# Column copies for one or one and a half of the sixteen gathers of a block

## What was changed

The node table is also kept feature-major in SBUF (`columns`: 64 partitions, one 4-byte column per node), drawn in the setup and in each node stage by a turn on TensorE and copies on ScalarE. The last 128 edges of a block (of one half, or of both in every other block of `edge1` and `edge2`) are no longer gathered: ScalarE and VectorE copy one column per edge, 64 x 4 bytes, at an address loaded into a register. `PICKS` splits them between the engines: ScalarE has 96 of 128 in `edge0`, 64 and 160 (of 128 and 256) in `edge1`, 64 and 128 in `edge2`, 80 of 128 in `edge3`; VectorE has the rest. Per two blocks 30, 29, 29 and 30 gathers stay of 32. SyncE issues the stores in place of ScalarE, one block late. The sequence of each engine is rewritten: the sum that takes no gathered rows is begun a block ahead, and the edge features of `edge0` take 8 products a block in place of 16.

```diff
+TAIL = P
+FIRST = 32896
+COPIED = {0: (1, 1), 1: (1, 2), 2: (1, 2), 3: (1, 1)}
+PICKS = {0: ((64, 96, 96), (64, 96, 96)), 1: ((32, 64, 64), (48, 112, 160)), 2: ((64, 64, 64), (128, 128, 128)), 3: ((48, 80, 80), (48, 80, 80))}
...
-        def gather(g, table, idx, s):
+        def gather(g, table, idx, s, copied):
             for j in range(T):
                 for half in range(2):
+                    if j < T - 1 or half >= copied:
                         nc.gpsimd.indirect_dma_start(...)
...
+        def load_names(sp, names, b, s, copied):
+            for half in range(copied):
+                sp.dma_start(names[:, half * TAIL:(half + 1) * TAIL],
+                             where_d[bass.ds(b[half], BK)][BK - TAIL:BK].rearrange("(o e) -> o e", o=1)).then_inc(s, 16)
...
+        def pick(engine, copy, picked, names, lo, hi):
+            to = picked[:].bitcast(U8)
+            for k in range(lo, hi, 32):
+                _, places = nc.values_load_multi_w_load_instructions(
+                    names[0:1, k:min(k + 32, hi)], engines=(engine,), min_val=FIRST, max_val=FIRST + 4 * (N - 1), ...)
+                for i, place in enumerate(places):
+                    half, e = divmod(k + i, TAIL)
+                    last = copy(to[half * F:(half + 1) * F, 4 * e:4 * e + 4], column_bytes[:, bass.ds(place - FIRST, 4)])
+            return last
...
+        def turn_tail(out, g, picked, copied, start):
+            if copied == 1:
+                nc.tensor.matmul(out, g[:, (T - 1) * P:T * P], ident[:], start=start, stop=False, skip_group_check=True)
+            return nc.tensor.matmul(out, ident[:], picked[:], start=start and copied == 2, stop=True, skip_group_check=True)
...
 # edge1; the other edge stages alike
                         def load(it, par):
...
-                            load_rows(sp, idx[par], src, rows, idx_in[par], 1)
+                            load_names(sp, names[par], rows, names_in[par], COP[par])
+                            wait_reuse(sp, gathered[par], it * GOT[par])
+                            load_tailed(sp, idx[par], src, rows, idx_in[par], COP[par])
...
-                        rounds(sp, load)
+                        def step(it, par):
+                            ahead_by(load, it, par, 2)
+                            ahead_by(store, it, par, -1)
+                        blocks(step, sp)
...
-                        staggered(pe, turn_in, turn_out)
+                        def step(it, par):
+                            ahead_by(turn_in, it, par, 0)
+                            ahead_by(turn_own, it, par, 1)
+                            ahead_by(multiply, it, par, 0)
+                            ahead_by(turn_out, it, par, 0)
+                        blocks(step, pe)
...
+                        def step(it, par):                      # ScalarE
+                            ahead_by(relu, it, par, 0)
+                            ahead_by(pick_first, it, par, 2)
+                            ahead_by(give, it, par, 0)
+                            ahead_by(pick_second, it, par, 2)
+                            ahead_by(pick_third, it, par, 1)
+                        blocks(step, act)
...
-                        rounds(dve, both)
+                        def step(it, par):                      # VectorE
+                            ahead_by(add, it, par, 0)
+                            ahead_by(fill, it, par, 1)
+                            ahead_by(scan, it, par, 0)
+                            ahead_by(copies, it, par, 2)
+                        blocks(step, dve)
...
-    nc = bacc.Bacc("TRN2", target_bir_lowering=False, num_devices=1, dynamic_dma_scratch_size=65536)
+    nc = bacc.Bacc("TRN2", target_bir_lowering=False, num_devices=1, dynamic_dma_scratch_size=32768)
```

More of the change, by code:

```diff
@@ L26 @@
 I32 = mybir.dt.int32
+U8 = mybir.dt.uint8
 AX = mybir.AxisListType.X
@@ L136, in dma_pair @@
             return [root.enter_context(nc.semaphore(f"{name}{i}")) for i in range(2)]
+        wide = sb("wide", [P, N])
+        columns = wide[0:F, :]
+        column_bytes = columns.bitcast(U8)
         X = sb("X", [NP, NT, F])
@@ L152, in gnn_kernel @@
         eps = sb("eps", [P, 1])
[L155 to L249, removed]
@@ L302, in load_mask, with load_tailed @@
                 sp.dma_start(buf[half * F:(half + 1) * F, :], row.partition_broadcast(F)).then_inc(s, 16)
-        def gather(g, table, idx, s):
+        def load_tailed(sp, buf, array, b, s, first):
+            for half in range(2):
+                rows = array[bass.ds(b[half], BK)]
+                cols = half * T
+                sp.dma_start(buf[:, cols:cols + 4], rows[0:HALF].rearrange("(p j) -> p j", j=4)).then_inc(s, 16)
+                sp.dma_start(buf[:, cols + 4:cols + 7], rows[HALF:BK - TAIL].rearrange("(p j) -> p j", j=3)).then_inc(s, 16)
+                if half >= first:
+                    sp.dma_start(buf[:, cols + 7:cols + 8], rows[BK - TAIL:BK].rearrange("(p o) -> p o", o=1)
+                                 ).then_inc(s, 16)
@@ L311, in gnn_kernel, with got_of @@
-        GOT = 2 * T * 16
-        def store_rows(act, buf, to, b, s, cols):
+                    if j < T - 1 or half >= copied:
+                        nc.gpsimd.indirect_dma_start(
+                            g[:, j * P + half * F:j * P + (half + 1) * F], None, table,
+                            IND(ap=idx[:, half * T + j:half * T + j + 1], axis=0)).then_inc(s, 16)
+        def got_of(layer):
+            return [(2 * T - copied) * 16 for copied in COPIED[layer]]
+        def pick(engine, copy, picked, names, lo, hi):
+            to = picked[:].bitcast(U8)
+            for k in range(lo, hi, 32):
+                _, places = nc.values_load_multi_w_load_instructions(
+                    names[0:1, k:min(k + 32, hi)], engines=(engine,), min_val=FIRST, max_val=FIRST + 4 * (N - 1),
+                    skip_runtime_bounds_check_because="they are four times the number of a node, plus FIRST")
+                for i, place in enumerate(places):
+                    half, e = divmod(k + i, TAIL)
+                    last = copy(to[half * F:(half + 1) * F, 4 * e:4 * e + 4], column_bytes[:, bass.ds(place - FIRST, 4)])
+            return last
@@ new lines, in pick_act, with pick_dve, parts_of, ahead_by @@
+        def pick_act(picked, names, lo, hi):
+            return pick(mybir.EngineType.Activation, nc.scalar.copy, picked, names, lo, hi)
+        def pick_dve(picked, names, layer, par):
+            return pick(mybir.EngineType.DVE, same_values, picked, names, PICKS[layer][par][2], COPIED[layer][par] * TAIL)
+        def parts_of(layer, par):
+            first, second, third = PICKS[layer][par]
+            return 1 + (second > first) + (third > second)
+        def ahead_by(fn, it, par, k):
+            if isinstance(it, int):
+                if 0 <= 2 * it + par + k < NB:
+                    fn((2 * it + par + k) // 2, (par + k) % 2)
+            else:
+                turn = (par + k) // 2
+                fn(it + turn if turn else it, (par + k) % 2)
@@ new lines, in blocks, with tail_order, blank @@
+        def blocks(step, eng):
+            for b in range(-2, 2):
+                step(b // 2, b % 2)
+            with eng.Fori(1, NIT - 1) as it:
+                step(it, 0)
+                step(it, 1)
+            for b in range(NB - 2, NB + 1):
+                step(b // 2, b % 2)
+        def tail_order(t):
+            return t[:, 0:HALF - TAIL].rearrange("f (p j) -> f j p", j=3)
+        def blank(dve, g, picked, layer, s):
+            for i in range(2):
+                if COPIED[layer][i] == 1:
+                    nc.vector.memset(g[i][:, (T - 1) * P:(T - 1) * P + F], 0.0).then_inc(s, 1)
+                    nc.vector.memset(picked[i][F:P, :], 0.0).then_inc(s, 1)
@@ new lines, in blanks, with column_view @@
+        def blanks(layer):
+            return 2 * sum(c == 1 for c in COPIED[layer])
+        def turn_tail(out, g, picked, copied, start):
+            if copied == 1:
+                nc.tensor.matmul(out, g[:, (T - 1) * P:T * P], ident[:], start=start, stop=False, skip_group_check=True)
+            return nc.tensor.matmul(out, ident[:], picked[:], start=start and copied == 2, stop=True, skip_group_check=True)
+        def column_view(c, a):
+            t = columns.rearrange("f (p c i a) -> f a c i p", c=NC, i=NPR, a=2)
+            return t[:, a, bass.ds(c, 1), :, :]
@@ L362, in edge0 @@
                     "counts_read", "counts_stored"))
-                s_num = ctx.sem("e0_numbers")
+                s_num, s_blank, act_picks, dve_picks = (ctx.sem(f"e0_{n}") for n in (
+                    "numbers", "blanked", "act_picks_begun", "dve_picks_begun"))
+                names_in, picked_act, picked_dve = (ctx.pair(f"e0_{n}") for n in ("names_in", "picked_act", "picked_dve"))
+                COP, GOT = COPIED[0], got_of(0)
                 gathered = dma_pair("e0_gathered")
@@ L370, in edge0 @@
```

(153 more changed lines are left out.)

405 lines of the change are left out of this document (311 added, 94 removed).

## What the kernel has to compute

```python
h = maximum(layernorm(x), 0)                                   # before every layer
# layer 0: sum of relu(h[src] + edge_attr_10 @ W_edge + b), then an MLP and batch norm
# layer 1: segment_max(relu([h[dst], h[src] - h[dst]] @ W1 + b1) @ W2 + b2, dst)
# layer 2: segment_sum((h @ W.T + b) * out_deg**-0.5 [src], dst) * in_deg**-0.5
# layer 3: m = relu(h[src] + edge_attr_64) + eps
#          a = exp(m - segment_max(m)[dst]); a / segment_sum(a); segment_sum(m * a), then an MLP
x = x + layer(h)                                               # after every layer
```

## Baseline

| | |
|---|---|
| time, median of 3 | 16755.17 us |
| profiled execution: own time, span of its trace | 16755.38 us, 16753.7 us |
| GpSimd (POOL) busy | 12358.2 us, 74% |
| VectorE (DVE) busy | 6802.5 us, 41% |
| TensorE (PE) busy | 6564.9 us, 39% |
| ScalarE (ACT) busy | 2370.5 us, 14% |
| indirect gathers | 12,544, 16 in each of 784 blocks |
| mean busy share of the DMA engines in 40 slices | 2 to 5 tenths |

### Profiler output for the unedited kernel

One profiled execution on the slowest core, in us unless ns is written; L12 is line 12 of the kernel. 1 busy time (PEld: TensorE's weight loads), 2 busy tenths in 40 slices (PEclk: granted clock), 3 DMA queues, 4 the chain that ended last, 5 costly groups with the idle time before them and its releaser, 6 DMA issues. The chain is left out here.

```text
span 16753.7 us, 144683 instructions
## 1 busy us (share of the span) xinstructions
PE 6564.9 (39%) x36852; PEld 5710.0 (34%) x36852; DVE 6802.5 (41%) x7639; ACT 2370.5 (14%) x4095; POOL 12358.2 (74%) x13058
## 2 busy tenths in 40 slices
PE   4666666665333333333311111111113333343434
PEld 4566556664222222222211111111113333333333
DVE  5555555554333333333321111111125666666665
ACT  1111111111111111111100000000002222222222
POOL 6777777776677777777777777777777777777775
PEclk7766677666666666666655555555556666666666
DMA  3333333332344444444322222222225555555552
GB/s 98 97 97 97 97 97 97 97 97 64 83 106 106 106 106 106 106 106 106 87 58 66 66 66 66 66 66 66 66 56 135 145 145 145 145 145 145 145 145 84
DMA packets 2538218, 1664.67 MB, mean 99 GB/s; under 512 B 1744493, under 2 KB 2045976, under 8 KB 2538054
## 3 DMA queue, kind: packets, MB, share of 16 engines
q1 hardware_dynamic: 1666054, 616.14, 15.0%
q0 software_dynamic: 417408, 431.46, 14.6%
q10 hardware_dynamic: 454720, 616.68, 10.3%
HBM read 919.51 MB, written 743.50 MB: 99 GB/s over the span
## 5 line engine op out<-in xcount | busy, mean ns | idle before, releaser
L307 POOL DMA_INDIRECT e_g<-table,e_idx x9408 | 8876.2, 943 | 2937.1 <-issue 2840.7
L307 POOL DMA_INDIRECT e_g<-table,e_sd x3136 | 2962.5, 945 | 1037.7 <-issue 939.3
L825 PE MATMUL e_zT<-ident,e_g 128*128 128x128 f32 x3136 | 900.2, 384 | 2541.3 <-DMA e_g<-table,e_idx 2541.3
L328 DVE TENSOR_TENSOR_SCAN e_R<-e_same,e_R,e_gT 128x512 f32<-128x512 bf16 x392 | 501.8, 1280 | 3420.7 <-PE e_gT L738 3400.2
L535 DVE TENSOR_TENSOR e_hot_low<-e_numbers,e_low 128x1024 bf16<-128x1024 f32 x784 | 956.6, 1220 | 1749.3 <-PE e_cnt L441 1731.5
L738 PE MATMUL e_gT<-ident,e_g 128*128 128x128 f32 x1568 | 385.9, 428 | 3220.8 <-DMA e_g<-table,e_idx 3220.8
L825 PEld LDWEIGHTS e_zT<-ident,e_g 128*128 128x128 f32 x3136 | 735.4, 289 | 2578.5 <-DMA e_g<-table,e_idx 2347.5
L684 DVE TENSOR_TENSOR_SCAN e_R<-e_reset,e_R,e_zW 128x512 f32<-128x512 bf16 x392 | 501.7, 1280 | 2650.3 <-PE e_zW L641 2623.1
L738 PEld LDWEIGHTS e_gT<-ident,e_g 128*128 128x128 f32 x1568 | 307.5, 224 | 3292.1 <-DMA e_g<-table,e_idx 3292.1
L460 PE MATMUL e_zT<-e_eaT,e_wpad 80*128 80x128 f32 x6272 | 1411.1, 369 | 0.0
L959 ACT COPY e_o<-e_oT 128x512 f32<-128x512 f32 x784 | 458.6, 586 | 6684.2 <-PE e_oT L950 6681.7
(11 more groups left out here) (233 smaller groups left out, 10482.2 us busy)
## 6 DMA issues: line engine op xcount, KB each, us to landing
stream<-e_o ACTq DMA_DIRECT2D x1176, 256.0 KB, 3.7
e_same<-same_d SPq DMA_DIRECT2D x1568, 128.0 KB, 3.2
stream<-e_o ACTq DMA_DIRECT2D x392, 512.0 KB
e_g<-table,e_idx POOLq DMA_INDIRECT x9408, 2.5
own_at_start<-e_zero SPq DMA_DIRECT2D x196, 512.0 KB
e_own<-own_at_start SPq DMA_DIRECT2D x784, 128.0 KB
e_eh<-in_edge_attr SPq DMA_DIRECT2D x784, 128.0 KB
maxes<-e_max ACTq DMA_DIRECT2D x196, 512.0 KB
```

What stands on the lines that cost most here:

```text
L307: nc.gpsimd.indirect_dma_start(g[:, j * P + half * F:j * P + (half + 1) * F], None, table, IND(ap=idx[:, half * T + j:half * T + j + 1], a ...
L825: nc.tensor.matmul(in_order(zT[q])[:, jj, :], g[par][:, j * P:(j + 1) * P], ident[:], start=True, stop=False)
```

## Timing with the edit

Change in run time: -3.1%.

The kernel after takes 16,237.74 us (median of 4 runs, 16,235.27 to 16,243.65) against 16,755.39 us before on the same chip: a ratio of 0.9691, 95% interval 0.9675 to 0.9708. That is 518 us faster where about 1,165 us were forecast. The profiled execution's span is 16,235.6 us.

The account below looks back on a forecast made before the run. GpSimd's gathers were taken to bound the edge stages, with the copies fitting on ScalarE and VectorE. 16755 - 1223 (980 gathers fewer) + 50 (columns, stage starts) = 15,582 us; predicted 15,590 us, range 15,500 to 15,950.

Parts of the forecast that it names:

- GpSimd bounds the edge stages, and a gather costs 1.25 us: Edge stages: 12,544 gathers at 1.248 us each make 15,655 us; 980 gathers fewer remove 1,223 us.
- A copy with its register load costs 100 to 150 ns: Column copies on ScalarE and VectorE: estimated cost of one copy on either engine, 100 to 150 ns.
- VectorE's smallest instruction: Profile before, VectorE: smallest instructions read as 154 ns, set beside 132 ns of room per copy in edge3.
- The copies fit in the time left on each engine, so GpSimd sets the pace: Edge stages: room per ScalarE copy 167 ns (edge0, edge3), 142 ns (edge1), per VectorE copy 132 ns (edge3).
- that fits nearly everywhere: Edge stages: copies at 100 to 150 ns fit the room left on ScalarE and VectorE nearly everywhere.
- the tightest: edge3: least room for the copies, 167 ns on ScalarE and 132 ns on VectorE; engines also wait for each other.
- 50 us for drawing the columns and for the stages' starts: Outside the gathers: 50 us added to the forecast time for drawing columns and starting stages.
- The way to the other side, ScalarE at 216 ns a copy: Edge stages: copies not overlapped, ScalarE sets the pace, kernel about 19,600 us; chance of slower 0.11.
- the sum of 15,582 us: Whole kernel: 16755 - 1223 + 50 = 15,582 us, from time before, gathers removed, and columns with stage starts.

## Review

### Why the prediction was right in its direction and wrong in its size

The main cause of the measured outcome: fewer gathers on GpSimd made the kernel 518 us faster, not about 1,165, because the rewritten order of the work and the stores on the engines made loops of waits longer than the gathers that remain. Two of the four edge stages fell short by 678 us together. The order is shown to hold all 394 us in `edge3` and about half of the 284 us in `edge1`.

- **GpSimd bounds the edge stages, and a gather costs 1.25 us.** Right where the pace stayed with GpSimd: `edge0` and `edge2` fell by 251.5 and 365.5 us, where 196 and 294 gathers fewer make 245 and 367.
- **A copy with its register load costs 100 to 150 ns.** About in the range on ScalarE, in it or below on VectorE, over all stages: ScalarE was busy for 7,398.9 us and idle ahead of copies for 3,221.7 us, so 98 to 141 ns for each of 75,264; VectorE 3,887.7 and 1,745.5 us, 77 to 112 ns for each of 50,176. The Trainium skill's "Perfetto Trace Analysis", section "Optimizing Scalar/DVE Operations", puts the overhead that keeps an engine busy at about 93 ns on ScalarE and 60 ns on VectorE for SBUF, with a profiled latency of about twice that. The trace agrees for ScalarE (98 ns from copy to copy, 189 ns duration) and stands above it for VectorE (77 and 193 ns). The 154 ns read as VectorE's smallest instruction before was not the smallest, a memset of 128 x 1 took 59 ns; no term of the sum hangs on it.
- **The copies fit in the time left on each engine, so GpSimd sets the pace.** This step ("that fits nearly everywhere") failed. It compared the room on each engine with the work put there, as if each could do its work at any time. There was room; what the sum left out was the order, which the same change had rewritten, and the waits between engines that follow from it.
- **`edge3`, 394 us short, slower than before by 149 us.** The prediction called this stage the tightest, as its engines wait for each other, but priced only the copies. With half of the copies left out the stage stayed at 4,052.8 us; with only SyncE's stores put ahead of its loads it fell from 4,050.3 to 3,653.1 us, all copies kept. The stores had been moved to the queue of the loads, behind a mask load that waits for VectorE's last scan, and VectorE's next block waits for the store of the maxima: 4.1 us of idle time in each block, where it was 1.8 us before. The prediction did not price the moved stores at all.
- **`edge1`, 284 us short.** VectorE's 96 copies stand ahead of a sum that ScalarE waits for, and ScalarE's last 48 ahead of a turn on TensorE that VectorE waits for. With these 48 done a step earlier, and no copy less on either engine, the stage took 3,654.1 us; it had taken 3,813.2 us, and 3,803.5 us with only `edge3` changed. With 32 of VectorE's copies left out it ran at the gathers' pace, 3,529.3 us, with ScalarE's load unchanged; whether order alone would give these last 125 us is not shown. Issuing the gathers' indices earlier took 27 us off, though the profile named them as GpSimd's releaser.
- **50 us for drawing the columns and for the stages' starts.** No row stood behind this term; all that is not an edge stage grew by 33 us.
- **The way to the other side, ScalarE at 216 ns a copy.** It did not come about: 98 ns from copy to copy.

With SyncE's stores put ahead of its loads in `edge3` and ScalarE's last 48 copies a step earlier in `edge1` the kernel took 15,673 us, 91 us above the sum of 15,582 us. `edge1` alone was still 125 us above the 3,529.3 us of the gathers' pace; the other terms came out a little under the sum.

### What to carry to other kernels

When work is taken off the engine that sets the pace, the room on the other engines is only half of the check. Follow each loop as well: for every in-order queue, write down what each entry waits for and who waits for it, above all where stores move to the queue of the loads or a batch of work goes in front of an instruction that another engine needs. An idle wait on the pacing engine may name only the last link of such a loop; taking that link away may only change its name. Here GpSimd's wait for the indices fell from 252.1 to 18.0 us in 3,000 us of `edge1`, and the stage of 3,813 us was 27 us shorter.

### What the runs showed of the hardware

- A copy of 64 x 4 bytes from an address in a register goes at 98 ns from copy to copy on ScalarE (32 in 3.14 us) and 76 ns on VectorE (32 in 2.42 us), about a half and two fifths of its listed duration of 189 and 193 ns. The gaps ahead of a batch of such copies, up to 2.4 us in a timeline of `edge1`, add to this.
- GpSimd's gathers kept their 943 ns in the mean, beside 50,176 copies on VectorE and with `dynamic_dma_scratch_size` halved from 65,536 to 32,768.
